# Expert lists with the table row stationary and the one-hot row moving

## Chip, cores and metric

The kernel runs on one core of a Trainium2 chip. The metric is the device time of one execution in microseconds (us). The engines are TensorE (PE for its matmuls, PEld for its weight loads), VectorE (DVE), ScalarE (ACT), GpSimd (POOL) and SyncE (SP, which here issues DMAs).

## What is computed

A gated block: cross attention with 16 heads, then a mixture of 8 experts. Only the expert part matters here.

```python
x = x + tanh(g_xattn) * attention(layernorm(x), ctx)       # 8 x 112 tokens of 512
t = layernorm(x).reshape(896, 512)
probs = softmax(t @ router_w)                              # 8 experts
top_k_probs, top_k_idx = top_k(probs, 4)
gates = scatter(top_k_probs / sum(top_k_probs), top_k_idx) # 896 x 8
h1 = silu(einsum('th,ehi->eti', t, w1))                    # 512 -> 1024
h2 = silu(einsum('eti,eij->etj', h1, w2))                  # 1024 -> 1024
out = einsum('eth,te->th', einsum('etj,ejh->eth', h2, w3), gates)
x = x + tanh(g_ffn) * out
```

## The kernel before

The attention comes first and is not touched. `build_experts` then normalises the rows, computes the router's gates, and builds two tables with the 112 positions of a batch on the partitions: `pos_tab[s, expert, b]`, the slot of token (b, s) in that expert's list (or a number outside it), and `row_tab[s, expert, b, 0:4]`, which holds the token's row number, a one, and the gate as two parts.

The work goes in items, one expert each; there are 8 here. Each engine runs a loop over the items, `w`, and inside it the same fixed order. An item has up to CAP = 512 tokens. Layer 1 is 8 steps (m = 0 to 7) of 4 blocks of three matmuls (lines 32, 33, 34 in `three_pass`, each with its own weight load), 12 in all; layer 2 is 8 steps (m = 8 to 15) of 8 blocks, 24 matmuls; then come 4 output blocks into `bank_y` of 24 matmuls each. The moving side is 512 columns wide, or 448 where the expert has few enough tokens (`by_width`). A step m ends with an increment of `h_done`.

While item w is computed, the list of item w + 1 is made, one batch b of 8 at a time:

- DVE, in its step m = b, compares `iota` with the slots: `hot` writes `onehot[:, b % HOT, :]`, 112 x 512 (line 1036). HOT is 3.
- PE, after the matmuls of step m = b + LAG (LAG is 2), waits for that one-hot and adds its part to `bank_t[:, 0:16]` in `lists_of`: four matmuls (line 1159), each with 128 columns of the one-hot as its stationary side and the 4 columns of `row_tab` as the moving one. The result has the list's slots on the partitions.
- DVE, in its step m = 10, copies `bank_t` to `lists` and works out `idx_next` and `gate_next` (`make_list`), for which POOL waits to gather the rows of item w + 1. PE turns these (`turn`, line 1169) after m = 14 and 15 and after output blocks 0 and 1.

The order of DVE inside a step is fixed by the code, and it matters here:

```python
for m in range(2 * FK):
    dve.wait_ge(h_hi_ready, 2 * FK * w + m + 1)
    v.tensor_tensor(h_lo[m // FK]...)              # line 1103
    if m >= FK or m % 2:
        unit(w, AHEAD + unit_of(m))                # w_lo, line 1031, after ACT's w_hi, line 925
    ...
    if m < B:
        hot(w + 1, m)                              # line 1036
```

ACT, in its step m, waits for `h_done`, runs two activations (`h_full`, line 950, and `h_hi`, line 951), and in the same steps as DVE's `unit` a third over 1024 columns (`w_hi`, line 925). All engines take their instructions in the order of the code. The first list, before the loop, is made in another form already: four table columns stationary and the one-hot moving (line 1176), a copy from PSUM by DVE (line 1041), and four transposes (line 1179).

Of the kernel before, what the change touches and what calls it, by code (L numbers as in the profile page):

```python
# [11 lines left out]
F32R = mybir.dt.float32r  # L12
U32 = mybir.dt.uint32

P = 128
B, S, D = 8, 112, 512
# [652 lines left out]
CAP = 512  # L669
BLK = CAP // P  # L670
# [4 lines left out]
UNIT = 1024  # L675
NU = 16
RAW = 4
HOT = 3
AHEAD = 4
RING = 8  # L680
ROWS = B * S + CAP
# [2 lines left out]
def build_experts(nc, io, out, keep):  # L684

    acc, ident, ffn_gate = keep["acc"], keep["ident"], keep["ffn_gate"]
    assert B * S <= CAP + WIDTHS[0]
    with ExitStack() as ctx:
        def sb(name, shape, dt=F32):
            return ctx.enter_context(nc.sbuf_tensor(name, shape, dt))  # L690

        def sem(name):
            return ctx.enter_context(nc.semaphore(name))
# [9 lines left out]
        bank_t = psum("bank_t", [P, 512])  # L703
# [7 lines left out]
        row_tab = sb("row_tab", [S, NIT, B, 4], F32R)  # L711
# [6 lines left out]
        gate = sb("gate", [P, BLK])  # L718
        lists = sb("lists", [P, BLK, 4])
        row_f = sb("row_f", [P, BLK])  # L720

        routing = ExitStack()

# [39 lines left out]

        onehot = sb("onehot", [S, HOT, CAP], F32R)
        xg = sb("xg", [P, BLK, D])
# [5 lines left out]
        y_sb = sb("y_sb", [P, BLK, D])  # L771
# [20 lines left out]
        unit_lo = sem("unit_lo")  # L792
        hot_ready = sem("hot_ready")
        hot_used = sem("hot_used")
        list_copied = sem("list_copied")
        list_turned = sem("list_turned")
        list_step = sem("list_step")
# [23 lines left out]

        TURN_H = (14, 15)
        TURN_Y = (0, 1)
        LAG = 2

        def unit_of(m):

# [140 lines left out]
        def _(dve):  # L968
            v = nc.vector
# [9 lines left out]
            for h, half in enumerate((range(0, B // 2), range(B // 2, B))):  # L979
                for b in half:  # L980
                    last = v.bn_stats(stats[:, b, :], acc[:, b, :])
# [53 lines left out]
                dve.wait_ge(hot_used, B * n + b + 1)  # L1035
                v.tensor_scalar(onehot[:, b % HOT, :], iota[:], pos_tab[:, bass.ds(n, 1), b], None, ALU.is_equal).then_inc(hot_ready, 1)

            def copy_list():

                dve.wait_ge(hot_used, B + HOT)  # L1040
                v.tensor_copy(y_sb[0:4, 0, :], bank_t[0:4, :]).then_inc(list_copied, 1)

            def make_list(n):

                if isinstance(n, int):
                    dve.wait_ge(list_turned, 1)
                else:
                    dve.wait_ge(hot_used, B * n + B + HOT)
                v.tensor_copy(lists[:], bank_t[:, 0:BLK * 4].rearrange("p (i c) -> p i c", c=4)).then_inc(list_step, 1)
                dve.wait_ge(list_step, 4 * n + 1)  # L1050
                v.tensor_scalar(row_f[:], lists[:, :, 1], -1.0, 1.0, ALU.mult, ALU.add).then_inc(list_step, 1)
                dve.wait_ge(list_step, 4 * n + 2)
                v.tensor_tensor(row_f[:], row_f[:], pad_row[:], ALU.mult).then_inc(list_step, 1)
                dve.wait_ge(list_step, 4 * n + 3)
                v.tensor_tensor(idx_next[:], row_f[:], lists[:, :, 0], ALU.add).then_inc(idx_ready, 1)  # L1055
                v.tensor_tensor(gate_next[:], lists[:, :, 2], lists[:, :, 3], ALU.add).then_inc(list_step, 1)
# [5 lines left out]
                                ALU.subtract).then_inc(xT_ready, 1)  # L1062

            dve.wait_ge(rows_stored, 64)
            for b in range(B):
                hot(0, b)
            copy_list()
            make_list(0)

            then(v.tensor_scalar(ovf[:], count[:], float(CAP), None, ALU.is_gt))  # L1070
# [29 lines left out]
            with dve.Fori(0, items) as w:  # L1100
                for m in range(2 * FK):
                    dve.wait_ge(h_hi_ready, 2 * FK * w + m + 1)
                    v.tensor_tensor(h_lo[m // FK][:, m % FK, 0:CAP], h_full[:, m % 2, 0:CAP], h_hi[m // FK][:, m % FK, 0:CAP].bitcast(F32),  # L1103
                                    ALU.subtract).then_inc(h_ready, 1)
                    if m >= FK or m % 2:
                        unit(w, AHEAD + unit_of(m))
                    if m == FK // 2:
                        dve.wait_ge(y_free, w + 1)
                        dve.wait_ge(list_step, 4 * w + 4)
                        v.tensor_copy(idx[:], idx_next[:])  # L1110
                        v.tensor_copy(gate[:], gate_next[:]).then_inc(cur_ready, 1)
                    if m < B:
                        hot(w + 1, m)
                    if m == B + LAG:
                        dve.wait_ge(cur_ready, w + 1)
                        make_list(w + 1)
                    if m in TURN_H:
                        turned(w + 1, TURN_H.index(m))
                for u in range(NU - 4, NU):
                    unit(w, AHEAD + u)  # L1120
                for i in range(len(TURN_Y)):
                    turned(w + 1, len(TURN_H) + i)

        @block.tensor
        def _(pe):
            mm = nc.tensor.matmul
# [7 lines left out]
            for b in range(B):  # L1134
                pe.wait_ge(xn2_ready, b + 1)
                for k in range(DK):
                    last = nc.tensor.transpose(bank_h[b % 3][:, k * S:(k + 1) * S], xn2[:, b, k * P:(k + 1) * P], ident[0:S, 0:S])  # L1137
# [11 lines left out]
            for b in range(B):  # L1149
                last = mm(bank_t[:, 2 * B * E:2 * B * E + E], ones_r[:], mask_r[:, b, :], start=(b == 0), stop=(b == B - 1), skip_group_check=True)  # L1150
# [3 lines left out]

            def lists_of(n, b):

                pe.wait_ge(hot_ready, B * n + b + 1)
                for i in range(BLK):
                    last = mm(bank_t[:, 4 * i:4 * i + 4], onehot[:, b % HOT, i * P:(i + 1) * P],  # L1159
                              row_tab[:, bass.ds(n, 1), b, :].rearrange("s o c -> s (o c)"),  # L1160
                              start=(b == 0 and i == 0), stop=(b == B - 1), skip_group_check=True)
                last.then_inc(hot_used, 1)

            def turn(n, i):
                if i and turn_bank(n, i) is bank_t:
# [6 lines left out]
            pe.wait_ge(tables_ready, 1)  # L1172

            for b in range(B):
                pe.wait_ge(hot_ready, b + 1)
                mm(bank_t[0:4, :], row_tab[:, 0, b, :], onehot[:, b % HOT, :], start=(b == 0), stop=(b == B - 1)).then_inc(hot_used, 1)  # L1176
            pe.wait_ge(list_copied, 1)
            for i in range(BLK):
                last = nc.tensor.transpose(bank_t[:, 4 * i:4 * i + 4], y_sb[0:4, 0, i * P:(i + 1) * P], ident[0:4, 0:4])
            last.then_inc(list_turned, 1)  # L1180
            for i in range(BLK):
                turn(0, i)
            items = items_count(pe)
            with pe.Fori(0, items) as w:
                pe.wait_ge(xT_ready, BLK * w + BLK)
                def layers(width):
                    for m in range(2 * FK):
                        layer2 = m >= FK
                        n = 2 * FK * w + m
                        u = unit_of(m)  # L1190
                        pe.wait_ge(unit_lo, NU * w + u + 1)
                        if m >= 3:
                            pe.wait_ge(h_ready, n - 2)
                        kk = FK if layer2 else DK
                        for k in range(kk):
                            if m == FK:
                                pe.wait_ge(h_ready, 2 * FK * w + k + 1)
                            at = slice(k * P, k * P + P) if layer2 else slice(k * 2 * P + (m % 2) * P, k * 2 * P + (m % 2) * P + P)
                            src_hi = h_hi[0][:, k, 0:width] if layer2 else xT_hi[:, k, 0:width]
                            src_lo = h_lo[0][:, k, 0:width] if layer2 else xT_lo[:, k, 0:width]  # L1200
                            last = three_pass(mm, bank_h[m % 3][:, 0:width], w_hi[:, u % RING, at], w_lo[:, u % RING, at], src_hi, src_lo,
                                              k == 0, k == kk - 1)
                        last.then_inc(h_done, 1)
                        if LAG <= m < B + LAG:
                            lists_of(w + 1, m - LAG)
                        if m in TURN_H:
                            turn(w + 1, TURN_H.index(m))

                by_width(pe, w, layers)
                for i in range(BLK):  # L1210
                    tok = slice(i * P, (i + 1) * P)
                    for u in range(12, NU):
                        if i == 0:
                            pe.wait_ge(unit_lo, NU * w + u + 1)
                        for c in range(2):
                            k = 2 * (u - 12) + c
                            if i == 0:
                                pe.wait_ge(h_ready, 2 * FK * w + FK + k + 1)
                            at = slice(c * D, (c + 1) * D)
                            last = three_pass(mm, bank_y[i][:, :], h_hi[1][:, k, tok], h_lo[1][:, k, tok], w_hi[:, u % RING, at], w_lo[:, u % RING, at],  # L1220
                                              k == 0, k == FK - 1)
                    last.then_inc(y_done, 1)
                    if i in TURN_Y:
                        turn(w + 1, len(TURN_H) + TURN_Y.index(i))
# [78 lines left out]
```

## Time and profile before

| | |
|---|---|
| median of 3 runs | 1401.34 us (1400.66 to 1403.53) |
| the profiled execution | 1402.2 us, of which the span of the trace is 1400.4 us |
| mean granted TensorE clock | 0.964 |
| PE busy | 1289.1 us (92% of the span) |
| PE weight loads | 1059.1 us (76%) |
| DVE busy | 715.8 us (51%) |
| ACT busy | 658.8 us (47%) |
| POOL busy | 377.4 us (27%) |
| first matmul of the expert loop | at 659.14 us |

Shares of busy time are averages over the span. A matmul's own duration includes its way through the array; matmuls overlap, so that what one costs in a row of many is the distance from its start to the start of the next.

### The profile page before, as it was taken

The numbers are of one execution on the slowest core, as the hardware profiler recorded it, in microseconds if no ns is written. First come the engines' busy times: TensorE is split into PE (matmuls) and PEld (weight loads), VectorE is DVE, ScalarE is ACT, GpSimd is POOL, SyncE is SP. The second block draws the span as 40 slices with busy tenths as digits, with TensorE's granted clock in tenths as the row PEclk, the third lists the DMA queues.
The fourth block names the chain that finished last, engine by engine and source line by source line (L and its number), as shares of the span: only waits on it lengthen the run. The fifth ranks groups of instructions, "written<-read, shape, count | busy, mean of one in ns | idle before, by whom it ended". The sixth has DMA issues, their size and how long they took to land.

```text
span 1400.4 us, 19429 instructions
## 1 busy us (share of the span) xinstructions
PE 1289.1 (92%) x6084; PEld 1059.1 (76%) x6085; DVE 715.8 (51%) x1276; ACT 658.8 (47%) x1246; POOL 377.4 (27%) x356
## 2 busy tenths in 40 slices
PE   1698999899989998975999999999999999999996
PEld 1475877587668776863877888989889888898885
DVE  3677647665677467645433443434534344343432
ACT  1575556655665566531433444445444434444432
POOL 1564435543553455321011011110111101111011
PEclk9699999999999999965999999999999999999998
DMA  5020012001100100063234244352534423434232
GB/s 171 28 70 10 1 42 65 0 0 54 52 0 0 54 0 0 0 217 109 76 121 109 87 143 99 134 131 94 172 83 135 120 90 122 118 131 131 82 120 45
DMA packets 47226, 112.65 MB, mean 80 GB/s; under 512 B 6063, under 2 KB 15953, under 8 KB 47169
## 3 DMA queue, kind: packets, MB, share of 16 engines
q1 hardware_dynamic: 39681, 94.23, 20.5%
q0 software_dynamic: 7488, 17.83, 6.5%
q14 instruction: 41, 0.34, 0.1%
q8 instruction: 16, 0.26, 0.1%
HBM read 97.88 MB, written 14.16 MB: 80 GB/s over the span
## 4 chain that ended last, share of the span: by engine, by line
PE 54%; DVE 1%; DMA 1%; issue 0%; POOL 0%; SPq 0%; ACT 0%; ACTq 0%; POOLq 0%; DVEq 0%
PE bank_h L32 13%; PE bank_h L33 12%; PE bank_h L34 12%; PE bank_y L32 4%; PE bank_y L34 4%; PE bank_y L33 4%; PE bank_t L1159 2%; PE bank_t L1169 1%; PE bank_t L1130 1%; PE bank_h L1137 0%; DMA iota<-in_iota 0%; DMA xg<-xn_rows,idx_next 0%; PE bank_t L1176 0%; SPq L850 0%; PE bank_y L1169 0%
## 5 line engine op out<-in xcount | busy, mean ns | idle before, releaser
L1103 DVE TENSOR_TENSOR h_lo<-h_full,h_hi 128x512 fp32r<-128x512 f32 x128 | 88.6, 692 | 363.7 <-ACT h_hi L951 363.7
L950 ACT ACTIVATE h_full<-bank_h 128x512 f32<-128x512 f32 x128 | 76.6, 599 | 304.6 <-PE bank_h L34 304.6
L32 PE MATMUL bank_h<-h_hi,w_hi 128*128 128x512 f32 (+1 forms) x512 | 197.2, 385 | 0.0
L33 PE MATMUL bank_h<-h_lo,w_hi 128*128 128x512 f32 (+1 forms) x512 | 194.4, 380 | 0.0
L34 PE MATMUL bank_h<-h_hi,w_lo 128*128 128x512 f32 (+1 forms) x512 | 194.4, 380 | 0.0
L1031 DVE TENSOR_TENSOR w_lo<-raw,w_hi 128x1024 fp32r<-128x1024 f32 x128 | 155.3, 1224 | 31.9 <-ACT w_hi L925 31.9
L925 ACT ACTIVATE w_hi<-raw 128x1024 fp32r<-128x1024 f32 x132 | 138.5, 1064 | 14.0 <-DMA raw<-in_units 14.0
L257 POOL TENSOR_TENSOR probs<-probs,rinv 112x375 f32<-112x375 f32 x128 | 103.7, 813 | 133.6 <-DVE rinv L439 133.6
L250 POOL TENSOR_TENSOR turned<-turned,sin_q 128x448 f32<-128x448 f32 x96 | 120.1, 1269 | 70.3 <-ACT turned L331 70.3
L891 POOL DMA_INDIRECT xg<-xn_rows,idx_next x36 | 37.9, 1054 | 371.4 <-DVE idx_next L1055 363.2
L900 POOL DMA_INDIRECT out_x<-y_sb,idx x32 | 50.5, 1579 | 299.4 <-ACT y_sb L963 294.6
L303 ACT ACTIVATE probs<-bank_b,nmax 112x375 f32<-112x375 f32 x128 | 73.5, 575 | 84.5 <-DVE nmax L433 82.7
L34 PEld LDWEIGHTS bank_h<-h_hi,w_lo 128*128 128x128 f32 x512 | 96.2, 188 | 15.3
L32 PEld LDWEIGHTS bank_h<-h_hi,w_hi 128*128 128x128 f32 x512 | 96.3, 188 | 14.3
L33 PEld LDWEIGHTS bank_h<-h_lo,w_hi 128*128 128x128 f32 x512 | 96.3, 188 | 14.3
L32 PE MATMUL bank_y<-w_hi,h_hi 128*128 128x512 f32 x256 | 103.1, 403 | 3.1 <-DVE w_lo L1031 3.1
L32 PE MATMUL bank_h<-xT_hi,w_hi 128*128 128x512 f32 (+1 forms) x256 | 101.7, 397 | 2.4 <-issue 2.4
L34 PE MATMUL bank_y<-w_hi,h_lo 128*128 128x512 f32 x256 | 101.2, 395 | 0.0
L33 PE MATMUL bank_y<-w_lo,h_hi 128*128 128x512 f32 x256 | 101.0, 394 | 0.0
L33 PE MATMUL bank_h<-xT_lo,w_hi 128*128 128x512 f32 (+1 forms) x256 | 97.9, 382 | 0.0
L34 PE MATMUL bank_h<-xT_hi,w_lo 128*128 128x512 f32 (+1 forms) x256 | 97.8, 382 | 0.0
L575 PE MATMUL bank_g<-roped,g_mat 128*128 128x448 f32 x192 | 82.6, 580 | 7.5 <-DVE roped L423 7.5
(208 smaller groups left out, 2664.1 us busy)
## 6 DMA issues: line engine op xcount, KB each, us to landing
raw<-in_units SPq DMA_DIRECT2D x132, 512.0 KB, 3.5
wq_raw<-in_wq SPq DMA_DIRECT2D x16, 256.0 KB, 2.7
wo<-in_wo SPq DMA_DIRECT2D x16, 256.0 KB, 2.8
wc_raw<-in_wc SPq DMA_DIRECT2D x16, 192.0 KB, 2.7
acc<-in_x SPq DMA_DIRECT2D x4, 448.0 KB, 6.1
out_x<-acc SPq DMA_DIRECT2D x1, 1792.0 KB, 12.7
xn_rows<-xn SPq DMA_DIRECT2D x1, 1792.0 KB, 15.0
wqr<-in_wqr SPq DMA_DIRECT2D x16, 96.0 KB, 2.6
```

Source lines behind the costliest of these rows:

```text
L32: mm(out, lhs_hi, rhs_hi, start=first, stop=False)
L33: mm(out, lhs_hi, rhs_lo, start=False, stop=False)
L34: return mm(out, lhs_lo, rhs_hi, start=False, stop=last)
L250: pool.tensor_tensor(v, v, sin_q[:, i:i + 1, :].to_broadcast([P, B // 2, S]), ALU.mult).then_inc(sine_ready, 1)
L257: pool.tensor_tensor(probs[:, hh, :], probs[:, hh, :], rinv[:, hh:hh + 1].to_broadcast([S, L]), ALU.mult).then_inc(prob_ready, 1)
L303: nc.scalar.activation(probs[:, hh, :], score_bank(b, hh)[0:S, 0:L], ACT.Exp, bias=nmax[:, hh:hh + 1], accum_out=rowsum[:, hh:hh + 1]).the ...
L575: last = mm(bank_g[1 - c][:, 0:TC], g_mat[:, k % 2, i, :], roped[:, c, i, :], start=(i == 0), stop=(i == QC - 1))
L900: pool.indirect_dma_start(sum_rows, bass.IndirectOffsetOnAxis(ap=idx[:, i:i + 1], axis=0), y_sb[:, i, :], None, compute_op=ALU.add).then_i ...
L925: nc.scalar.activation(w_hi[:, u % RING, :], raw[:, u % RAW, :], ACT.Copy).then_inc(unit_hi, 1)
L950: nc.scalar.activation(h_full[:, m % 2, :], bank_h[m % 3][:, :], ACT.Silu)
L1031: v.tensor_tensor(w_lo[:, u % RING, :], raw[:, u % RAW, :], w_hi[:, u % RING, :].bitcast(F32), ALU.subtract).then_inc(unit_lo, 1)
L1103: v.tensor_tensor(h_lo[m // FK][:, m % FK, 0:CAP], h_full[:, m % 2, 0:CAP], h_hi[m // FK][:, m % FK, 0:CAP].bitcast(F32), ALU.subtract).th ...
```

## The change

The lists of all items are now made in the form in which the first one was: `row_tab`'s four columns are the stationary side and the whole one-hot row is the moving one, one matmul in place of four. DVE first copies the item's table rows to `row_cur`. The result has 4 partitions and 512 columns, so DVE copies it to `list_rows` and PE turns it in four small transposes. HOT goes from 3 to 2 and LAG from 2 to 1. So PE waits for the one-hot of batch b after step m = b + 1; the copy is in DVE's step 8, PE waits for the copy ahead of step 10 and turns it after that step, and `make_list` stays in DVE's step 10.

```diff
-HOT = 3
+HOT = 2
+        row_cur = sb("row_cur", [S, B, 4], F32R)
+        list_rows = sb("list_rows", [4, CAP])
+        row_ready = sem("row_ready")
-        LAG = 2
+        LAG = 1
-            def copy_list():
-
-                dve.wait_ge(hot_used, B + HOT)
-                v.tensor_copy(y_sb[0:4, 0, :], bank_t[0:4, :]).then_inc(list_copied, 1)
+            def pick_rows(n):
+
+                dve.wait_ge(hot_used, B * n + HOT)
+                v.tensor_copy(row_cur[:], row_tab[:, bass.ds(n, 1)].rearrange("s o b c -> s (o b) c")).then_inc(row_ready, 1)
+
+            def copy_list(n):
+
+                dve.wait_ge(hot_used, B * n + B + HOT)
+                v.tensor_copy(list_rows[:], bank_t[0:4, :]).then_inc(list_copied, 1)
 
             def make_list(n):
 
-                if isinstance(n, int):
-                    dve.wait_ge(list_turned, 1)
-                else:
-                    dve.wait_ge(hot_used, B * n + B + HOT)
+                dve.wait_ge(list_turned, n + 1)
@@ DVE, before the loop
+            pick_rows(0)
             for b in range(B):
                 hot(0, b)
-            copy_list()
+            copy_list(0)
             make_list(0)
@@ DVE, in the loop
+                    if m == 0:
+                        pick_rows(w + 1)
                     if m < B:
                         hot(w + 1, m)
-                    if m == B + LAG:
+                    if m == B - 1 + LAG:
+                        copy_list(w + 1)
+                    if m == B + LAG + 1:
                         dve.wait_ge(cur_ready, w + 1)
                         make_list(w + 1)
@@ PE
             def lists_of(n, b):
 
+                if b == 0:
+                    pe.wait_ge(row_ready, n + 1)
                 pe.wait_ge(hot_ready, B * n + b + 1)
+                mm(bank_t[0:4, :], row_cur[:, b, :], onehot[:, b % HOT, :],
+                   start=(b == 0), stop=(b == B - 1)).then_inc(hot_used, 1)
+
+            def turn_list():
+
                 for i in range(BLK):
-                    last = mm(bank_t[:, 4 * i:4 * i + 4], onehot[:, b % HOT, i * P:(i + 1) * P],
-                              row_tab[:, bass.ds(n, 1), b, :].rearrange("s o c -> s (o c)"),
-                              start=(b == 0 and i == 0), stop=(b == B - 1), skip_group_check=True)
-                last.then_inc(hot_used, 1)
+                    last = nc.tensor.transpose(bank_t[:, 4 * i:4 * i + 4], list_rows[:, i * P:(i + 1) * P], ident[0:4, 0:4])
+                last.then_inc(list_turned, 1)
@@ PE, in the loop
+                        if m == B + LAG + 1:
+                            pe.wait_ge(list_copied, w + 2)
...
                         if LAG <= m < B + LAG:
                             lists_of(w + 1, m - LAG)
+                        if m == B + LAG + 1:
+                            turn_list()
```

## Rows read from the trace of the kernel before

**Rows 1.** Waits by engine and line, 660 to 1400 us: total, times, longest.
```profile
DVE h_lo L1103 <- ACT h_hi L951: 363.7, 124, 13.7
...
PEld bank_y L32 <- issue: 3.3, 1, 3.3
PE bank_y L32 <- DVE w_lo L1031: 3.1, 1, 3.1
```

**Rows 2.** PE in order of time, item 2 (512 columns): start, duration, line.
```profile
761.98 0.40 PE L32 MATMUL bank_h<-xT_hi,w_hi 128*128 128x512 f32 x1
...
764.79 0.40 PE L32 MATMUL bank_h<-xT_hi,w_hi 128*128 128x512 f32 x1
...
767.60 0.50 PE L1159 MATMUL bank_t<-row_tab,onehot 112*128 x4
...
768.28 0.39 PE L33 MATMUL bank_h<-xT_lo,w_hi 128*128 128x512 f32 x1
...
770.84 0.50 PE L1159 MATMUL bank_t<-row_tab,onehot 112*128 x4
```

**Rows 3.** PE in order of time, item 3 (448 columns).
```profile
856.74 0.37 PE L32 MATMUL bank_h<-xT_hi,w_hi 128*128 128x448 f32 x1
...
859.22 0.37 PE L32 MATMUL bank_h<-xT_hi,w_hi 128*128 128x448 f32 x1
...
861.69 0.50 PE L1159 MATMUL bank_t<-row_tab,onehot 112*128 x4
...
864.55 0.50 PE L1159 MATMUL bank_t<-row_tab,onehot 112*128 x4
```

**Rows 4.** Line 34 by form, 659 to 1400 us: which items are wide.
```profile
L34 PE MATMUL bank_h<-xT_hi,w_lo x256: 358/379/628, 660.2 to 1317.4; 128*128 128x512 f32 x64, 128*128 128x448 f32 x64
```

**Rows 5.** DVE in order of time, item 2; in brackets what idle time ended on.
```profile
763.90 0.48 DVE L1036 TENSOR_SCALAR onehot<-iota,pos_tab 112x512 fp32r<-112x512 f32 x1
...
767.05 1.22 DVE L1031 TENSOR_TENSOR w_lo<-raw,w_hi 128x1024 fp32r<-128x1024 f32 x1 [0.25 <-ACT w_hi L925]
768.19 0.48 DVE L1036 TENSOR_SCALAR onehot<-iota,pos_tab 112x512 fp32r<-112x512 f32 x1
```

**Rows 6.** DVE in order of time, item 3.
```profile
858.67 0.48 DVE L1036 TENSOR_SCALAR onehot<-iota,pos_tab 112x512 fp32r<-112x512 f32 x1
...
862.63 0.48 DVE L1036 TENSOR_SCALAR onehot<-iota,pos_tab 112x512 fp32r<-112x512 f32 x1
...
883.61 1.23 DVE L1031 TENSOR_TENSOR w_lo<-raw,w_hi 128x1024 fp32r<-128x1024 f32 x1 [0.26 <-ACT w_hi L925]
```

**Rows 7.** The first list, before the loop, all engines in order of time.
```profile
640.57 3.45 DVE L1036 TENSOR_SCALAR onehot<-iota,pos_tab 112x512 fp32r<-112x512 f32 x8 [0.23 <-DVE row_tab L1026]
641.17 0.08 PEld L1176 LDWEIGHTS bank_t<-onehot,row_tab 112*4 112x4 f32 x1 [2.28 <-DVEq L1027]
...
642.37 0.08 PEld L1176 LDWEIGHTS bank_t<-onehot,row_tab 112*4 112x4 f32 x1 [0.38 <-DVE onehot L1036]
...
644.81 0.68 DVE L1041 COPY y_sb<-bank_t 4x512 f32<-4x512 f32 x1 [0.79 <-PE bank_t L1176]
645.55 0.50 PEld L1179 LDWEIGHTS bank_t<-ident,y_sb 4*128 4x128 f32 x4 [1.39 <-DVE y_sb L1041]
```

**Rows 8.** PE around four transposes of the gathered rows, item 1.
```profile
726.08 0.60 PE L1169 MATMUL bank_t<-ident,xg 128*128 128x128 f32 x4
...
726.75 0.39 PE L33 MATMUL bank_h<-h_lo,w_hi 128*128 128x512 f32 x1
```

**Rows 9.** PE in layer 2 of item 3: the list group after m = 9.
```profile
886.73 0.50 PE L1159 MATMUL bank_t<-row_tab,onehot 112*128 x4
```

**Rows 10.** Stretches: length, busy time of PE, PEld, DVE, ACT, POOL, granted clock, DMA.
```profile
659.00:664.00 5.00, 4.86 (x15) 3.87 (x15) 0.00 (x0) 0.28 (x1) 0.00 (x0) 0.66 0.51 193
...
732.00:736.00 4.00, 0.93 (x7) 0.61 (x6) 2.31 (x3) 3.68 (x6) 0.00 (x0) 1.00 0.15 57
736.00:744.00 8.00, 8.00 (x37) 6.48 (x37) 5.53 (x6) 3.92 (x5) 0.68 (x1) 1.00 0.73 248
```

More of the change, by code:

```diff
@@ L1174, in _ @@
             for b in range(B):
-                pe.wait_ge(hot_ready, b + 1)
-                mm(bank_t[0:4, :], row_tab[:, 0, b, :], onehot[:, b % HOT, :], start=(b == 0), stop=(b == B - 1)).then_inc(hot_used, 1)
+                lists_of(0, b)
             pe.wait_ge(list_copied, 1)
-            for i in range(BLK):
-                last = nc.tensor.transpose(bank_t[:, 4 * i:4 * i + 4], y_sb[0:4, 0, i * P:(i + 1) * P], ident[0:4, 0:4])
-            last.then_inc(list_turned, 1)
+            turn_list()
             for i in range(BLK):
@@ L1205, in layers @@
                             lists_of(w + 1, m - LAG)
+                        if m == B + LAG + 1:
+                            turn_list()
                         if m in TURN_H:
```

## The prediction

> **What bounds the kernel now.** I read the page first, then the waits by engine, then the expert loop in order of time. From 659 us on PE hardly ever stops: the waits of that half name PE once, for 3.1 us, and the time that the other engines lose is lost waiting for it [rows 1]. In an item the starts of PE's matmuls follow each other at a fixed distance. In a wide item (512 columns) a step of layer 1 without a list takes 764.79 - 761.98 = 2.81 us, so one matmul costs 2.81 / 12 = 0.23 us [rows 2]. In a narrow item (448 columns) it is 859.22 - 856.74 = 2.48 us, or 0.21 each [rows 3]. Half of the matmuls of layer 1 are wide and half narrow [rows 4], which makes four items of each kind. So every 0.1 us added on PE in the loop is added to the end, and every one saved there is saved, as long as what PE needs next is ready. The reader should hold two clocks beside each other: when PE comes to a list, and when DVE has its one-hot.
>
> **What a list costs PE now, and after.** From the start of a group of four list matmuls to the second matmul behind it are 768.28 - 767.60 = 0.68 us; an ordinary matmul takes 0.23 of these, so a group costs 0.45 [rows 2]. The distance between groups says the same: 770.84 - 767.60 = 3.24, less 2.81, is 0.43. In the narrow item 864.55 - 861.69 = 2.86 us; less 0.45 leaves 2.41 for the step [rows 3], and I use 2.43, between that and 2.48. The new matmul moves 512 columns past 4, and its load is short (0.08 us before the loop [rows 7]); in the loop no such one is seen. Its bounds are 0.23, an ordinary wide matmul, and 0.45, no better than the group; it has the moving side of the ordinary one, so I take 0.23. That saves 0.22 x 8 = 1.76 us per item, 14.1 us over 64 lists, if nothing waits.
>
> Here the Trainium skill bears on the case, in "TensorE: Matmul & The Clock Gate", sections "LDWEIGHTS (loading the stationary operand)" and "Back-to-back issue gap". A load costs by its columns at 1.2 GHz whatever its rows, and a matmul by its moving columns at 2.4 GHz. By this the group's four loads are about 0.43 us, which agrees with the 0.45 of the rows, and the new matmul is 0.216, so that the saving would be near 15 us. The same section gives 0.131 us for a matmul of 512 columns in a sustained stream; the rows show 0.23 for it, and the measurement decides.
>
> **When the one-hot is ready.** This is where the change costs. Take b = 1, made in DVE's step 1. PE ends step 1 at 764.79, ACT does its three activations, DVE does h_lo, waits for w_hi, does w_lo from 767.05, and only then the one-hot, from 768.19 to 768.67 [rows 5]. That is 3.88 us from the end of the step. In the narrow item it is the same: 859.22 to 862.63 + 0.48 = 863.11, 3.89 us [rows 3, 6]. It does not depend on the width, because h_full, h_lo and w_lo don't. With LAG 2 PE came to that list at 770.84, 2.2 us after it was ready. With LAG 1 it comes there after list 0 and step 2, which is 0.23 + 2.81 = 3.04 us from the end of step 1 in a wide item and 0.23 + 2.43 = 2.66 in a narrow one. Both are less than 3.89: PE waits, and the whole of layer 1 behind it in PE's order waits too (step 3 on, and then ACT and DVE for it). The same holds for b = 3 and 5, whose DVE steps have a `unit` too. It does not hold for b = 7, which is asked for after step 8, a step of 24 matmuls (5.6 us wide, 4.9 narrow), nor for even b, where the one-hot follows h_lo at once: for b = 2, DVE is free at the end of one-hot 1 and needs some 1.3 us more, while PE has a list and a step to do.
>
> To the 3.89 comes the time from DVE's end to PE's start. The first one-hot of the first list ended at 640.57 + 0.48 = 641.05 and its load began at 641.17, 0.12 later; eight in 3.45 us are 0.424 apart, so the fourth ended at 642.32, and its load began 0.05 later [rows 7]. I take 0.15, the larger of these and a little for the load that is no longer hidden; bounds 0.05 and 0.25. So a stall is 3.89 + 0.15 - 3.04 = 1.00 us in a wide item and 3.89 + 0.15 - 2.66 = 1.38 in a narrow one, three of each per item: 12 x 1.00 + 12 x 1.38 = 28.6 us. After each stall the next one starts from the same point, since the chain is counted from PE's own end of step, so earlier stalls give no later slack.
>
> **The rest.** For b = 0, the one-hot ended 2.40 us after step 0 in the wide item (761.98 to 764.38) and 2.41 in the narrow one (856.74 to 859.15) [rows 2, 3, 5, 6]. `pick_rows` goes ahead of it. The trace has no copy of 112 x 32; it costs DVE more than nothing and less than the 0.48 of a one-hot, and I take 0.15. Then 2.40 + 0.15 + 0.15 = 2.70 us stands against 2.81 (no stall) and 2.48 (a stall of 0.23, in four items: 0.9 us). The same copy lies once in the chain ahead of the loop: 0.15.
>
> The four transposes of the list: four of gathered rows cost 726.75 - 726.08 - 0.23 = 0.44 us [rows 8]; the four loads of the first list took 0.50 us at the lower clock [rows 7], so at full clock they could be had for 0.25. Loads of 128 columns are what the present group pays for too, so I take 0.40, in 8 items 3.2 us. The wait for the copy ahead of step 10 costs nothing, and this covers it: in the narrow item w_lo of step 8 ends at 884.84, and the copy takes 0.68 [rows 6, 7], which ends it at 885.5, while step 9 ends near 886.5 (886.73 [rows 9], less 0.22 for the cheaper list after step 8). Without that cover of 1.0 us each 0.1 would cost 0.8 over the items. `make_list` stays in step 10 behind two activations, which take longer than 0.40, so gathers, SP's loads and POOL's queue keep their times. HOT = 2 asks for list b - 2 before one-hot b, which PE issued a step earlier; nothing new.
>
> **Sum.** Wide item: 3.00 - 1.76 + 0.40 = 1.64. Narrow: 4.14 + 0.23 - 1.76 + 0.40 = 3.01. Four of each: 6.6 + 12.0, and 0.15 ahead of the loop: +18.8 us. The profiled execution took 1402.2 us (span 1400.4), 0.9 above the median of the runs, so 1421.0 on its scale, and 1420 against the median.
>
> Bounds: the hand-over at 0.05 or 0.25 moves this by -2.4 or +2.4; transposes at 0.25 or 0.44, -1.2 or +0.3; `pick_rows` at 0 or 0.48, -0.7 or +2. A list matmul dearer than 0.23 only counts for the 5 of 8 lists not hidden in a chain (b = 0, 2, 4 are): at 0.45 it is +8.8, less likely. The forecast's own range is 1413 to 1429.
>
> **Rivals.** *The one-hots are in time.* Then only the saving stands: -14.1 + 3.2 + 0.2 = -10.7 us, 1391 us. For it speaks that the trace shows no wait of PE for a one-hot and DVE is half idle; against it, that DVE's idle time lies ahead of h_lo, waiting for ACT, not between h_lo and the one-hot. It decides where the 24 stalls average under 0.44 us: the chain would have to be 3.1 us, not 3.9. Chance 0.08. If stalls and saving cancel, 1401: chance 0.03.
>
> *The clock falls in the stalls.* After PE's long rest ahead of the loop it ran at the lower of its two levels (1.2 GHz) at first: 15 matmuls in 4.86 us where 3.5 would do, 1.4 us lost, at a mean grant of 0.66 [rows 10]. If each of 24 stalls did that, +33 us more, 1454 us. Against it: around PE's single wait of 3 us in the loop the grant stays 1.00, and behind it too [rows 10]. Chance 0.04.
>
> *The stall is there but the list's matmul is as dear as the group*, 0.45: 1429 us; chance 0.05. It lies within the range.
>
> **Numbers.** The forecast has 0.80. Faster by over 0.2% (what a measurement of this kernel can tell from no change, 2.8 us) 0.08, within 0.03, slower 0.89. Between 1409 and 1431 lie the forecast with its bounds and the dear matmul, 0.85; the other three cases, 0.15, are left out.
>
> **What would show it.** The waits of the changed kernel should list PE (or its loads) waiting for DVE onehot, 24 times and a few more, some 29 us in total, longest 1.4; in a narrow item the distance from the end of step 1 to list 1 should be 4.0 us, and the one-hot should still end 3.89 after the step; list matmul to next matmul 0.23; the granted clock near 0.96. I am wrong if DVE comes to the odd one-hots earlier than now, if restarting PE costs well over 0.15 each time, or if the clock falls.

## The result, and the profile after

The changed kernel takes 1423.09 us (median of 4 runs, 1420.9 to 1424.51) against 1402.07 for the kernel before in the same comparison (4 runs): a ratio of 1.0148, 95% interval 1.0131 to 1.0166. It is slower by 21 us. The profiled execution took 1423.41 us, its span 1421.6.

The chain of work that ended last, of the changed kernel, shares of the span:

```profile
PE 48%; issue 3%; ACT 3%; DVE 2%; DMA 1%; POOL 0%; SPq 0%; ACTq 0%; DVEq 0%; POOLq 0%
```

ACT has come into the chain with 3%: something that PE used to outrun now holds it. The waits by engine and line of the changed kernel, from 660 us on, say what; beside [rows 1] two rows that name DVE's one-hot are new:

```profile
PEld bank_t L1170 <- DVE onehot L1039: 32.8, 29, 1.5
...
PE bank_t L1170 <- DVE onehot L1039: 21.6, 24, 1.1
```

The 24 waits are the three of each item that the prediction named. A matmul is drawn 0.16 us into the place of the next (0.39 long, 0.23 apart), so the stalls themselves come to 21.6 + 24 x 0.16 = 25.4 us. The row of the loads (PEld) is larger: it counts from the end of the load before, and has five short waits more, which hardly hold a matmul. Here is the first of item 2's three stalls, PE in order of time:

```profile
767.59 0.40 PE L34 MATMUL bank_h<-xT_hi,w_lo 128*128 128x512 f32 x1
767.82 0.40 PE L1170 MATMUL bank_t<-onehot,row_cur 112*4 112x512 f32 x1
768.06 0.39 PE L32 MATMUL bank_h<-xT_hi,w_hi 128*128 128x512 f32 x1
...
770.62 0.39 PE L34 MATMUL bank_h<-xT_hi,w_lo 128*128 128x512 f32 x1
771.77 0.40 PE L1170 MATMUL bank_t<-onehot,row_cur 112*4 112x512 f32 x1 [0.75 <-DVE onehot L1039]
772.00 0.39 PE L32 MATMUL bank_h<-xT_hi,w_hi 128*128 128x512 f32 x1
...
774.78 0.40 PE L1170 MATMUL bank_t<-onehot,row_cur 112*4 112x512 f32 x1
```

The lists of b = 0, 1 and 2 start at 767.82, 771.77 and 774.78. From the second to the third are 3.01 us, which is what a list (0.24, from 767.82 to 768.06) and a step take when nothing is waited for. From the first to the second are 3.95: a stall of 0.94 by this reading. DVE in the same time:

```profile
770.09 1.23 DVE L1034 TENSOR_TENSOR w_lo<-raw,w_hi 128x1024 fp32r<-128x1024 f32 x1 [0.25 <-ACT w_hi L928]
771.23 0.48 DVE L1039 TENSOR_SCALAR onehot<-iota,pos_tab 112x512 fp32r<-112x512 f32 x1
```

Step 1 ended at 767.82, where list 0 starts, and the one-hot is done at 771.71: 3.89 us, the length in [rows 5, 6] within 0.01. PE's list matmul starts 0.06 later. The chain of that stretch goes through the very instructions of the prediction (start, length):

```profile
768.51 0.59 ACT h_hi L954
769.11 0.96 ACT w_hi L928
...
771.23 0.49 DVE onehot L1039
771.72 0.04 issue
771.77 0.40 PE bank_t L1170
```

In a narrow item, against [rows 3], PE and then DVE:

```profile
863.31 0.37 PE L34 MATMUL bank_h<-xT_hi,w_lo 128*128 128x448 f32 x1
863.61 0.40 PE L1170 MATMUL bank_t<-onehot,row_cur 112*4 112x512 f32 x1
...
867.46 0.40 PE L1170 MATMUL bank_t<-onehot,row_cur 112*4 112x512 f32 x1 [1.04 <-DVE onehot L1039]
```
```profile
866.93 0.48 DVE L1039 TENSOR_SCALAR onehot<-iota,pos_tab 112x512 fp32r<-112x512 f32 x1
```

The lists are 3.85 us apart where the next pair without a wait is 2.70 apart. List 0 had itself waited 0.1 us here: it starts 0.30 after the last matmul of step 1, and not 0.20. So the step ended at 863.51, and from there to the end of the one-hot at 867.41 are 3.9 us again.

Two costs of the form stand beside this. The transposes of the list, behind step 10 of item 2:

```profile
805.73 0.40 PE L34 MATMUL bank_h<-h_hi,w_lo 128*128 128x512 f32 x1
806.06 0.41 PE L1176 MATMUL bank_t<-ident,list_rows 4*128 4x4 f32 x4
806.39 0.50 PE L32 MATMUL bank_h<-h_hi,w_hi 128*128 128x512 f32 x1
806.73 0.39 PE L33 MATMUL bank_h<-h_lo,w_hi 128*128 128x512 f32 x1
```

Without the transposes, L34 to L33 would be two ordinary distances, 2 x 0.23 us. Here it is 1.00 us, so the four transposes cost 1.00 - 2 x 0.23 = 0.54. And the first list, ahead of the loop, on DVE (compare [rows 7]):

```profile
640.09 0.88 DVE L1039 TENSOR_SCALAR onehot<-iota,pos_tab 112x512 fp32r<-112x512 f32 x2
...
641.34 0.91 DVE L1039 TENSOR_SCALAR onehot<-iota,pos_tab 112x512 fp32r<-112x512 f32 x2 [0.38 <-PE bank_t L1170]
...
645.27 0.68 DVE L1049 COPY list_rows<-bank_t 4x512 f32<-4x512 f32 x1 [0.68 <-PE bank_t L1170]
```

With two buffers DVE waits for PE at every second one-hot: from the first one-hot to the copy are 5.18 us, before they were 644.81 - 640.57 = 4.24.

### The profile page after: what moved, and what is told of

The parts are those of the page before. It is cut to its first block, busy times and chain, and to the rows that moved or that the text cites. A ratio compares the mean times of both kernels' runs of the same rounds, so it can differ in the third digit from the quotient of the medians.

```text
span 1421.6 us, 19086 instructions
## 1 busy us (share of the span) xinstructions
PE 1289.8 (91%) x5924; PEld 1037.8 (73%) x5925; DVE 722.0 (51%) x1293; ACT 658.8 (46%) x1246; POOL 377.3 (27%) x356
## 4 chain that ended last, share of the span: by engine, by line
PE 48%; issue 3%; ACT 3%; DVE 2%; DMA 1%; POOL 0%; SPq 0%; ACTq 0%; DVEq 0%; POOLq 0%
PE bank_h L32 11%; PE bank_h L34 10%; PE bank_h L33 10%; PE bank_y L32 4%; PE bank_y L34 4%; PE bank_y L33 4%; ACT w_hi L928 2%; PE bank_t L1170 1%; ACT h_hi L954 1%; DVE onehot L1039 1%; PE bank_t L1184 1%; PE bank_t L1140 1%; PE bank_h L1147 0%; DMA iota<-in_iota 0%; DMA xg<-xn_rows,idx_next 0%
## 5 line engine op out<-in xcount | busy, mean ns | idle before, releaser
L32 PE MATMUL bank_h<-h_hi,w_hi 128*128 128x512 f32 (+1 forms) x512 | 196.7, 384 | 0.0
L34 PE MATMUL bank_h<-h_hi,w_lo 128*128 128x512 f32 (+1 forms) x512 | 195.3, 381 | 0.0
L33 PE MATMUL bank_h<-h_lo,w_hi 128*128 128x512 f32 (+1 forms) x512 | 194.5, 380 | 0.0
L32 PEld LDWEIGHTS bank_h<-h_hi,w_hi 128*128 128x128 f32 x512 | 96.0, 188 | 17.1 <-issue 0.2
L33 PEld LDWEIGHTS bank_h<-h_lo,w_hi 128*128 128x128 f32 x512 | 96.2, 188 | 16.2
L34 PEld LDWEIGHTS bank_h<-h_hi,w_lo 128*128 128x128 f32 x512 | 96.0, 187 | 16.2
L32 PE MATMUL bank_y<-w_hi,h_hi 128*128 128x512 f32 x256 | 103.9, 406 | 2.8 <-issue 2.8
L34 PE MATMUL bank_y<-w_hi,h_lo 128*128 128x512 f32 x256 | 101.8, 398 | 0.0
L33 PE MATMUL bank_y<-w_lo,h_hi 128*128 128x512 f32 x256 | 101.6, 397 | 0.0
L32 PE MATMUL bank_h<-xT_hi,w_hi 128*128 128x512 f32 (+1 forms) x256 | 98.4, 385 | 2.4 <-issue 2.4
L33 PE MATMUL bank_h<-xT_lo,w_hi 128*128 128x512 f32 (+1 forms) x256 | 98.0, 383 | 0.0
L34 PE MATMUL bank_h<-xT_hi,w_lo 128*128 128x512 f32 (+1 forms) x256 | 97.9, 382 | 0.0
```

The lines of the kernel that those rows point to most:

```text
L32: mm(out, lhs_hi, rhs_hi, start=first, stop=False)
L33: mm(out, lhs_hi, rhs_lo, start=False, stop=False)
L34: return mm(out, lhs_lo, rhs_hi, start=False, stop=last)
```

## The experiments

Two theories were put against each other. The order theory: the loss is PE's wait for the odd one-hots, and the form by itself is a gain. The form theory: the one matmul with its copy and transposes is what costs. A third came up in reading the trace: the narrow matmuls follow each other at 0.205 us in the changed kernel where they often did at 0.200 before (the pace theory).

**1. The form alone.** The changed kernel with LAG back at 2 (HOT stays 2):

```diff
-        LAG = 1
+        LAG = 2
```

> Order theory (PE waits for the odd one-hots, which DVE makes 3.9 us after the end of its step, and the new form itself is cheaper): with LAG 2 no list finds its one-hot missing; 64 lists save 0.22 us each (14.1), 8 groups of transposes cost 0.54 each (4.3), the first list costs 1.0 more, so 1402 - 14.1 + 4.3 + 1.0 = 1393 us, and PE waits for a one-hot nowhere in the loop. Form theory (the new form with its copy and transposes is what costs): no faster than 1402, near 1420. Pace theory (the new form leaves the 448-column matmuls at 0.205 us instead of 0.201): 4 x 288 x 0.004 = 4.6 us of the gain is lost, 1398.

1398.35 us (5 runs, 1397.68 to 1399.21) against 1402.94; ratio 0.9965 (0.9951 to 0.9979). No wait of PE for a one-hot is left in the loop. So the form gains, and the form theory falls. But it gains 4.6 us and not the 8.8 of the order theory: the number is near the pace theory's. The trace shows that the pace is not the whole gap. Its span is 3.0 us shorter than before (1397.4 for 1400.4). Of the missing 5.8 us the four narrow items hold 3.7 (together they are 1.2 us shorter, where 8 x 0.22 less 0.54 for the transposes is 1.22 for each), item 1's output blocks 1.5 (they run in part at the lower clock, see experiment 8), and the start of the loop 0.5 (it comes 1.5 us later than before, 1.0 expected).

**2. The order alone.** The kernel before with its four list matmuls, with LAG 1 and HOT 2, `make_list` still in step 10:

```diff
-HOT = 3
+HOT = 2
-        LAG = 2
+        LAG = 1
-                    if m == B + LAG:
+                    if m == B + LAG + 1:
```

> Order theory: the old four matmuls with LAG 1 and HOT 2 wait as the new ones do, less what the dearer group already fills: 3.94 - 0.45 - 2.81 = 0.68 us in a wide item, 3.94 - 0.45 - 2.42 = 1.07 in a narrow one, 12 of each: 21 us, and 1 us for the first list: 1424 us. Form theory: the form of before stays as fast as before, 1402.

1432.03 us (1429.23 to 1433.81); ratio 1.0210 (1.0193 to 1.0227). The order alone loses more than the whole change. It is 8 us over the expected. PE waits for the same 24 one-hots, and the first stall of item 2 shows where a part of the excess comes from. The waits, then PE and DVE of this kernel:

```profile
PE bank_t L1159 <- DVE onehot L1036: 18.4, 24, 1.0
```
```profile
768.99 0.50 PE L1159 MATMUL bank_t<-row_tab,onehot 112*128 x4
...
773.02 0.60 PE L1159 MATMUL bank_t<-row_tab,onehot 112*128 x4 [0.62 <-DVE onehot L1036]
773.48 0.48 PE L32 MATMUL bank_h<-xT_hi,w_hi 128*128 128x512 f32 x1
```
```profile
772.40 0.48 DVE L1036 TENSOR_SCALAR onehot<-iota,pos_tab 112x512 fp32r<-112x512 f32 x1
```

The one-hot ends at 772.88 and the first matmul of the group starts 0.14 later, not 0.06, and from there to the next L32 are 0.46 us, not 0.36 as in [rows 2] (767.96 in that trace): after a wait the group costs 0.08 + 0.10 us more, and its first load of 128 columns, with no matmul beside it, is the likely reason. That is some 0.2 us for each of 24 stalls. The item lengths below show the same.

**3. One-hot first.** The changed kernel, with the order of DVE's step turned round:

```diff
                 for m in range(2 * FK):
...
-                    if m >= FK or m % 2:
-                        unit(w, AHEAD + unit_of(m))
...
                     if m < B:
                         hot(w + 1, m)
+                    if m >= FK or m % 2:
+                        unit(w, AHEAD + unit_of(m))
```

> The changed kernel with DVE's one-hot ahead of its w_lo in the odd steps. Order theory: every one-hot is ready 2.45 us after the end of its step, before PE asks (2.7 or 3.0 us), so 1402 - 14.1 + 4.3 + 1.0 = 1393 us, with LAG and HOT as in the change; w_lo starts 0.2 us later and nobody waits for it. Form theory: 1423, as the change. Pace theory: 1398.

1398.15 us (6 runs, 1397.71 to 1398.71); ratio 0.9963 (0.9951 to 0.9976). With LAG 1 and HOT 2 kept, two lines in another order give back 25 us. DVE and then PE, item 2:

```profile
767.52 0.69 DVE L1109 TENSOR_TENSOR h_lo<-h_full,h_hi 128x512 fp32r<-128x512 f32 x1 [1.62 <-ACT h_hi L954]
768.13 0.48 DVE L1039 TENSOR_SCALAR onehot<-iota,pos_tab 112x512 fp32r<-112x512 f32 x1
768.53 1.22 DVE L1034 TENSOR_TENSOR w_lo<-raw,w_hi 128x1024 fp32r<-128x1024 f32 x1
```
```profile
766.21 0.40 PE L1170 MATMUL bank_t<-onehot,row_cur 112*4 112x512 f32 x1
...
769.23 0.39 PE L1170 MATMUL bank_t<-onehot,row_cur 112*4 112x512 f32 x1
```

The one-hot ends at 768.61, 0.6 before PE wants it, and the lists are 3.02 us apart. No matmul of the loop waits for a one-hot in this trace; only loads do, 5 times, 1.4 us in sum.

**4. More delay.** The changed kernel with one more DVE instruction ahead of each odd one-hot; its result is not used:

```diff
                 dve.wait_ge(hot_used, B * n + b + 1)
+                if b % 2:
+                    v.tensor_scalar(list_rows[:], iota[0:4], pos_tab[0:4, bass.ds(n, 1), b], None, ALU.is_equal)
                 v.tensor_scalar(onehot[:, b % HOT, :], ...)
```

> The changed kernel with one more DVE instruction of the one-hot's length (a comparison into list_rows, whose result is not used) ahead of each odd one-hot. Order theory: DVE's instructions there are 0.42 us apart, so each of the 24 waits grows by that, 10.1 us, and the first list by 4 x 0.42 = 1.7: 1423 + 12 = 1435 us. Form theory (the cost is in the form, PE's waits are hidden): 1423 to 1425.

1434.27 us (1433.26 to 1435.95); ratio 1.0227 (1.0210 to 1.0244), 11.2 more than the change, 12 expected. PE's waits of this kernel:

```profile
PE bank_t L1172 <- DVE onehot L1041: 31.0, 24, 1.5
```

The same 24 waits, 9.4 us more in sum than in the changed kernel (31.0 - 21.6). DVE's added instruction and the one-hot behind it:

```profile
780.97 0.47 DVE L1040 TENSOR_SCALAR list_rows<-iota,pos_tab 4x512 f32<-4x512 f32 x1
781.37 0.47 DVE L1041 TENSOR_SCALAR onehot<-iota,pos_tab 112x512 fp32r<-112x512 f32 x1
```

The two start 0.40 apart. From the end of the step to the end of the one-hot (781.84 for the list before at 777.57) are now 4.27 us in place of 3.89, and 24 x 0.38 = 9.1; a wide item grows by 97.53 - 96.39 = 1.14 = 3 x 0.38. What DVE is late by there, PE pays in full, though DVE is busy for half of the span only.

**5. The third buffer.** The changed kernel with HOT at 3. To make room the list's copy goes to `y_sb[0:4, 0, :]` in place of `list_rows`:

```diff
-HOT = 2
+HOT = 3
```

> The changed kernel with three one-hot buffers (the list's copy lies in y_sb, to make room). Order theory: in the loop nothing moves, 24 waits of PE stay; ahead of it the eight one-hots are 0.42 us apart again instead of 1.17 for two, and the first list is 0.9 us shorter: 1422 us. If the third buffer mattered in the loop: under 1415.

One run: 1422.14 us. The 24 waits are all there. Ahead of the loop the eight one-hots run through (DVE, this kernel):

```profile
640.02 3.44 DVE L1038 TENSOR_SCALAR onehot<-iota,pos_tab 112x512 fp32r<-112x512 f32 x8
644.26 0.68 DVE L1048 COPY y_sb<-bank_t 4x512 f32<-4x512 f32 x1 [0.79 <-PE bank_t L1169]
```

4.24 us to the copy again. In this trace the buffer count matters there and nowhere else.

**6. The best of these.** One-hot first and HOT 3:

> One-hot first, and three one-hot buffers (the list's copy in y_sb). Order theory: as with the one-hot first alone, less 0.9 us ahead of the loop: 1397 us; PE waits for no one-hot in the loop.

1396.24 us (4 runs, 1395.02 to 1397.25) against 1402.89 (13 runs); ratio 0.9949 (0.9932 to 0.9966). This beats both kernels; against the one-hot first with HOT 2 it is 1.9 us less, from two comparisons, where 0.9 was expected.

**7. Does the short load set the pace?** As experiment 3, the list's copy in `y_sb`, and the list's matmul with 128 stationary columns, of which 4 are the table's:

```diff
-        row_cur = sb("row_cur", [S, B, 4], F32R)
+        row_cur = sb("row_cur", [S, B + P // 4, 4], F32R)
...
-                mm(bank_t[0:4, :], row_cur[:, b, :], onehot[:, b % HOT, :],
+                mm(bank_t[:, :], row_cur[:, b:b + P // 4, :].rearrange("s c d -> s (c d)"), onehot[:, b % HOT, :],
```

> The kernel with the one-hot first (1398 us), but with 128 stationary columns in the list's matmul (the four of the table and 124 that only fill; their sums are left out of the list), and the list's copy in y_sb. Pace theory in its narrow form (the load of only 4 columns is what leaves the 448-column matmuls at 0.205 us): the pace returns to 0.201, about 4.6 us less, less what the longer load costs: 1394 us. If the short load has nothing to do with it: 0.204 to 0.206 stays, 1398.

1400.26 us (10 runs, 1398.99 to 1402.81), ratio 0.9984 (0.9974 to 0.9993). The pace does not return to 0.200 (0.2045 to 0.209, by step, in its narrow items), and the kernel is 2 us slower than with the short load in experiment 3. The short load is not what sets the pace.

**8. The kernel before once more.**

> The kernel before, profiled once more. The first item's output blocks begin after PE has waited 2.8 to 3.1 us; in all five traces with the new form or the new order PE then ran at the lower clock for eight matmuls (0.43 us each, 1.5 us lost), in the trace of before not. If that comes with the change, this trace shows 0.23 us there again; if it is a matter of the single execution, it may show 0.43. 1402 us either way.

1401.38 us, a second trace of before. It bears on two things. The first: no lower clock at item 1's output blocks in it either. Stretches from the start of these blocks, first of this trace, then of the changed kernel (length, PE, PEld, DVE, ACT, POOL, granted clock, DMA):

```profile
734.40:738.70 4.30, 4.19 (x18) 3.43 (x19) 4.30 (x5) 2.47 (x3) 0.00 (x0) 1.00 0.54 133
```
```profile
737.30:741.60 4.30, 4.27 (x12) 3.37 (x13) 4.14 (x5) 2.20 (x3) 0.00 (x0) 0.60 0.51 148
```

The second: the narrow pace. In the first trace of before it ran, in item 3, from the list after step 9 at 886.73 [rows 9] to the first turn:

```profile
911.19 0.60 PE L1169 MATMUL bank_t<-ident,xg 128*128 128x128 f32 x4
```

24.46 us, less 0.45 for the list: 120 matmuls at 0.200 us. In item 4 of the second trace the same stretch is:

```profile
971.05 0.50 PE L1159 MATMUL bank_t<-row_tab,onehot 112*128 x4
```
```profile
996.28 0.60 PE L1169 MATMUL bank_t<-ident,xg 128*128 128x128 f32 x4
```

25.23 us, 0.2065 each. So the kernel before has two paces. In this stretch seven of the eight narrow items of its two traces keep the faster and this one the slower; in the first steps of layer 1 four of these seven keep the slower. In the changed kernel (item 3) there is a third, between them:

```profile
899.51 0.36 PE L33 MATMUL bank_h<-h_lo,w_hi 128*128 128x448 f32 x1
...
918.94 0.60 PE L1184 MATMUL bank_t<-ident,xg 128*128 128x128 f32 x4
```

19.43 us for 95, or 0.2045. Its steps between list 7 and the transposes run at 0.206 to 0.207.

**Item lengths**, from the first matmul of layer 1 to that of the next item, of the profiled executions (us). Items 1 and 8 are wide too and are left out: one has the clock's rise, the other ends with the kernel.

| | wide (items 2, 6) | narrow (items 3, 4, 5, 7) |
|---|---|---|
| before | 95.10 | 85.68 to 86.02 |
| before, second trace | 95.10 | 85.64 to 86.62 |
| the change | 96.39 to 96.41 | 89.34 to 89.37 |
| 1: the form alone | 93.63 | 85.59 to 85.60 |
| 2: the order alone | 97.73 to 97.75 | 89.37 to 89.70 |
| 3: one-hot first | 93.63 | 85.66 to 85.73 |
| 4: more delay | 97.53 to 97.54 | 90.46 to 90.49 |

## Why the prediction was right

It said 1420 us, range 1409 to 1431, slower; 1423 was measured. Its stated bounds add up to 1416 to 1425 without the dear list matmul, which 1423 lies within too. By its steps:

- **PE bounds the loop**: right. Experiment 4 puts 0.38 us on DVE at 24 places, 9.1 us, and gets 11 at the end, of which 1.4 come from the first list.
- **The chain of 3.89 us** from step to odd one-hot: right within 0.01 us at all 24 stalls, counted from the end of the step, and independent of width. That PE cannot go on meanwhile agrees with the Trainium skill, "TensorE: Matmul & The Clock Gate", section "Step-by-step: what each phase is for": only weight loads are pulled ahead, matmuls stay in program order. The trace agrees: none of step 3's matmuls starts before list 1.
- **The hand-over at 0.15** was too long; the odd one-hots are followed by PE in 0.06. So the stalls are 0.9 in a wide item (1.00 forecast) and 1.15 to 1.25 in a narrow one (1.38): the differences of list starts give 12 x 0.91 + 4 x (1.15 + 1.25 + 1.24) = 25.5 us in place of 28.6. The stall for b = 0 in a narrow item is 0.1 at most (list 0 starts 5.00 us after the item; 24 matmuls at 0.204 are 4.90), not 0.23; `pick_rows` puts the one-hot off by 0.08, not 0.15.
- **The list matmul at 0.23, the saving of 14.1**: right in the wide items, 0.24 in the trace. The form alone takes 95.10 - 93.63 = 1.47 us from a wide item, more than the forecast's 1.76 - 0.40 = 1.36. In a narrow item it takes only 0.1 to 0.4. The slower pace eats the rest: the sum of the prediction had no term for it, and it is 0.8 to 1.1 us per narrow item, some 4 us in all.
- **The transposes at 0.40**: 0.54, 1.1 us more over 8 items.
- **HOT = 2, "nothing new"**: wrong ahead of the loop, where no step of PE stands between two lists; the first list takes 0.94 us longer there (experiment 5 takes it back). In the loop it was right.
- **The clock stays**: right for the 24 stalls: from 766 to 790 us (item 2) and from 862 to 886 (item 3), with three stalls each, the granted clock is 1.00. Once it fell elsewhere, at item 1's output blocks, for 1.5 us (24.89 us for the blocks where before has 23.37).

Too long stalls and the missed terms nearly cancel: 25.5 - 14.1 + 4.3 (transposes) + 0.4 (b = 0) + 0.6 (start of the loop at 659.73 for 659.14) + 4 (pace) + 1.5 (clock) = 22 against 21.2 between the two spans. So the total is nearer than its parts, and that is luck. The wide items were forecast at +1.64 and are +1.3; the narrow ones at +3.01 and are +3.3 to +3.7.

Of the rivals none came: the one-hots were not in time, the list matmul is not as dear as its group, and the clock did not fall in the stalls.

## What to carry to other kernels

When a consumer is moved one step nearer to its producer, count from the same event on both sides: what the producer's queue does from there to the item, in its fixed order, against what the consumer does from there until it asks. An engine that is half idle can still be late for each of its items, and a saving on the bounding engine makes it ask sooner. Here it was enough to put the small urgent instruction ahead of the long one that nobody waits for: the same change with that order is a gain of 0.4% (0.5% with the third buffer), not a loss of 1.5%.

## What was not expected of the hardware

- Matmuls of 448 columns with a load of 128 columns each have several paces at the same granted clock of 1.00: 0.200 and 0.2065 us in before, changing from item to item and within an item, and mostly 0.2045 to 0.207 in every kernel with the new form. Those of 512 columns keep 0.233 to 0.234 in steps without a list. The kernel of experiment 2, with the old form, has again long stretches at 0.200. So the long stretches at 0.200 go with the old form, though not every narrow item of it has them, and the short load is not what ends them (experiment 7); what sets the pace is open.
- At the start of item 1's output blocks PE rests for 2.6 to 3.1 us in every kernel. In both traces of before (rests of 3.1 and 2.6 us) it goes on at full clock; in all eight others (the changed kernel and experiments 1 to 7) it ran at the lower level for some eight matmuls, 1.5 us lost. Neither the length of the rest nor the stalls ahead of it are the cause: the longest and the shortest rest are those of before, and experiments 1 and 3 have no stalls. What is the cause was not found.
- After a wait, a group that begins with a load of 128 columns costs about 0.2 us more than in the stream (experiment 2); one that begins with a load of 4 columns costs nothing that the rows show.
- Experiment 2's profiled execution took 1429.2 us, and there the excess over the expected is accounted for: its span is 27.0 us longer than before (1427.4 for 1400.4), 22 were expected, and the dearer groups after a wait (4 to 5 us) and the clock (1.5) make up the rest. Its other three runs lie 2.5 to 4.6 us higher (1431.7 to 1433.8); why stays open.
